# GpSimd's first sum of a slot behind the slot's logits, and VectorE's four masked products of a tile together

**Trace summary.** The page is one execution under the profiler, slowest core; times in us unless marked ns, Lnnn a source line. Parts: engine busy times, 40 slices in busy tenths (PEclk is TensorE's granted clock), DMA queues, the critical chain, the costliest instruction groups (busy, mean ns, idle before and its releaser), DMA issues. The chain is left out here.

```text
span 1287.3 us, 16602 instructions
## 1 busy us (share of the span) xinstructions
PE 874.8 (68%) x3888; PEld 371.5 (29%) x3888; DVE 1106.8 (86%) x2386; ACT 672.4 (52%) x1546; POOL 825.8 (64%) x454
## 2 busy tenths in 40 slices
PE   7792579465885578655795658856687468957554
PEld 3341234132331224212341323313243123413111
DVE  4624898998989899898989989898998999897994
ACT  5351357552674447553485536654376444855553
POOL 5959865678657766667656786577675877632002
PEclk9896799687995889877997879959898779969667
DMA  6857467755586556665567555866557746443550
GB/s 221 287 169 304 154 227 278 287 211 222 172 340 222 212 204 244 262 249 205 208 262 284 202 229 199 314 224 245 205 207 268 280 171 246 163 163 131 202 189 34
DMA packets 48647, 286.31 MB, mean 222 GB/s; under 512 B 5408, under 2 KB 7584, under 8 KB 21920
## 3 DMA queue, kind: packets, MB, share of 16 engines
q1 hardware_dynamic: 48560, 285.50, 60.1%
HBM read 281.28 MB, written 4.19 MB: 222 GB/s over the span
## 5 line engine op out<-in xcount | busy, mean ns | idle before, releaser
L707 ACT ACTIVATE exps<-adjt,low 128x512 f32<-128x512 f32 x512 | 337.8, 688 | 174.9 <-DVE adjt L505 174.7
L313 POOL TENSOR_TENSOR k_rows<-pair 128x1024 f32<-128x1024 f32 (+1 forms) x192 | 370.9, 1941 | 27.7 <-PE work L828 19.9
L924 PE MATMUL acc<-adjt,weighed 128*64 128x512 f32 x1024 | 302.2, 724 | 119.4 <-ACT weighed L718 119.2
L505 DVE SCALAR_TENSOR_TENSOR adjt<-adjt,dst,exps 128x512 f32<-128x512 f32 x512 | 361.6, 743 | 19.8 <-ACT exps L707 15.5
L495 DVE CUSTOM_DVE_ANT_0 adjt<-adjt,src_row 128x2048 f32<-128x2048 f32 x128 | 335.8, 2623 | 38.1 <-issue 23.0
L322 POOL TENSOR_TENSOR deg_inv<-deg,minus_half 128x1 f32<-128x1 f32 x128 | 189.7, 1483 | 169.1 <-DVE deg L470 169.0
L456 DVE CUSTOM_DVE_ANT_0 k_rows<-k_rows,gate 128x1024 f32<-128x1024 f32 (+1 forms) x192 | 260.5, 1380 | 29.6 <-POOL k_rows L313 24.8
L849 PE MATMUL acc<-k_rows,scaled 128*64 128x512 f32 (+3 forms) x640 | 184.2, 585 | 50.8 <-ACT scaled L633 50.8
L849 PE MATMUL acc<-left,scaled 128*64 128x512 f32 (+3 forms) x576 | 159.0, 540 | 39.6 <-ACT scaled L633 39.5
L623 ACT ACTIVATE left<-work 128x512 f32<-128x512 f32 (+3 forms) x288 | 147.6, 517 | 45.5 <-PE work L828 34.7
L828 PE MATMUL work<-cst,k_rows 128*128 128x128 f32 x960 | 147.4, 288 | 24.8 <-ACT left L623 11.1
(11 more groups left out here) (63 smaller groups left out, 815.9 us busy)
## 6 DMA issues: line engine op xcount, KB each, us to landing
adjt<-adj_t SPq DMA_DIRECT2D x128, 1024.0 KB, 5.1
pair<-adj_pairs SPq DMA_DIRECT2D x80, 1024.0 KB, 5.2
pair<-adj_pairs SPq DMA_DIRECT2D x16, 896.0 KB, 5.0
pair<-adj_pairs SPq DMA_DIRECT2D x16, 768.0 KB, 6.1
pair<-adj_pairs SPq DMA_DIRECT2D x16, 640.0 KB, 4.0
pair<-adj_pairs SPq DMA_DIRECT2D x16, 512.0 KB, 3.7
pair<-adj_pairs SPq DMA_DIRECT2D x16, 384.0 KB, 3.3
x_in<-x_rows SPq DMA_DIRECT2D x8, 512.0 KB, 6.5
```

What stands on the lines that cost most here:

```text
L313: nc.gpsimd.tensor_tensor(k_rows[:, at:at + w], p[:, 0:w], p[:, w:2 * w], ALU.add).then_inc(s_sum, 1)
L505: nc.vector.scalar_tensor_tensor(a, a, dst[:, j:j + 1], exps[:, (q % 2) * CHUNK:(q % 2 + 1) * CHUNK], ALU.is_lt, ALU.mult, part_sum[:, 4 * ...
L707: nc.scalar.activation(exps[:, (q % 2) * CHUNK:(q % 2 + 1) * CHUNK], adjt[j % ADJT_SLOTS][:, q * CHUNK:(q + 1) * CHUNK], ACT.Exp, bias=low ...
L924: m = pe.matmul(chunk_of(acc1, q), weighed[j % 2][:, :], adjt[j % ADJT_SLOTS][:, q * CHUNK:(q + 1) * CHUNK], start=(j == 0), stop=False)
```

**Timings so far.**

| | before |
|---|---|
| time, median of 3 runs | 1288.72 us (1288.13 to 1291.39) |
| span of the profiled execution | 1287.3 us |
| VectorE (DVE) busy | 1106.8 us, 86% |
| TensorE (PE) busy | 874.8 us, 68% |
| GpSimd (POOL) busy | 825.8 us, 64% |
| ScalarE (ACT) busy | 672.4 us, 52% |
| mean granted TensorE clock | 0.844 |

**Task.**

```python
# layer 0
h  = relu(layernorm(x))
Ws = 0.5 * (W + swapaxes(W, -1, -2))
K  = Ws * sigmoid(U @ U.T)
d  = rsqrt(maximum(K.sum(-1), 1e-12))
x  = x + w_scale * einsum('bnm,bmc->bnc', K * d[:, :, None] * d[:, None, :], h)
# layer 1
h  = relu(layernorm(x)) @ Wl
lh = leaky_relu(h, 0.2)
e  = (lh @ a[:64])[:, :, None] + (lh @ a[64:])[:, None, :]
dj = 0.8 * adj + 0.2 * e
att = softmax(where(dj > 0, dj, -1e12), axis=1)
x  = x + relu(einsum('bij,bjo->bio', att, h))
```

**Modification.** GpSimd waits for the logits of tile j of graph b before the sums of the first row of slot j, and before each of the sums ahead. VectorE makes the masked products of chunks 2 and 3 right behind those of chunks 0 and 1, and the K products of the slot's first row only then, ahead of those of its second row. The work is otherwise the same.

```diff
-            def row(b, r, units):
+            def row(b, r, units, after_logits=None):
 
                 if r >= 2:
                     invert_degree(b, r - 2)
+                if units and after_logits is not None:
+                    pool.wait_ge(s_t, after_logits)
                 for n in units:
                     sum_unit(b, n)
...
                     if l0:
-                        for r in ROWS_AT.get(j, []):
-                            row(b + 1, r, SUM_IN.get(r, []))
+                        rows = ROWS_AT.get(j, [])
+                        for r in rows:
+                            row(b + 1, r, SUM_IN.get(r, []), TILES * b + j + 1 if r == rows[0] else None)
...
                     if more:
                         for n in SUMS_AHEAD_AT.get(j, []):
+                            pool.wait_ge(s_t, TILES * b + j + 1)
                             sum_unit(b + 2, n)
...
                     if l0 and j == J_NORM:
                         variance(2 * (b + 1) + 1)
-                    if rows:
-                        make_k(b + 1, K_IN.get(rows[0], []))
                     if j == TILES - 1:
                         flags(b)
                     masked(b, j - 1, (2, 3))
-                    for r in rows[1:]:
+                    for r in rows:
                         make_k(b + 1, K_IN.get(r, []))
```

**Effect.** New time over old: 1.0048, so close to no change.

The changed kernel takes 1295.97 us (median of 5 runs, 1295.35 to 1297.89) where the kernel before took 1290.66 us beside it (median of 5 runs too, the three of above among them, 1288.13 to 1292.31). The ratio is 1.0048, with a 95% interval of 1.0035 to 1.0061: slower by half a per cent, where 1284 us and a gain were forecast. The profiled execution has a span of 1294.3 us against 1287.3.

What follows compares the result with a forecast made beforehand. VectorE, 86% busy, was taken as the bound. Per graph, 4.2 us of gain less 3.3 us of cost left 0.9 us, times 8 about 7 us, shaded to 5: 1284 us, range 1268 to 1302.

Steps and rivals of the forecast that it cites:

- The cost of the uncovered exponentials: VectorE, tiles 3 and 5 to 8: without the covering K product it stands about 0.4 us in each, 2.0 us per graph.
- Fewer collisions of K products: Tiles 1 and 2: with masked products put together, a sum runs beside them unblocked; gain about 1.7 us per graph.
- Fewer collisions of logits: Tiles 9 to 15: GpSimd's wait stops sums made ahead from holding logits; gain 2.5 of 5.3 us lost per graph.
- The later K row: K comes some 1.4 us later; the degree already waiting 2.20 us for the transposed row waits about 1.3 us more.
- the strongest case against it: TensorE and ScalarE get rows late; degrees wait 1.5 us in two further tiles per graph, 24 us more, about 1307 us.
- The chance of 0.32 on slower: Whole kernel: slower by over 0.3% had chance 0.32, against 0.45 for faster by over 0.3% and 0.23 for within 0.3%.

**Why the prediction was wrong.**

A slot is the stretch from one logits operation of VectorE to the next, 16 of them per graph; slots 1 to 9 also carry the rows of layer 0. A collision is time by which a VectorE operation is held while GpSimd runs a sum or another operation of its own.

The main cause of the half per cent: VectorE's new order costs about 1.1% and GpSimd's waits give back about 0.8%. With the order alone the kernel took 1306.92 us (ratio 1.0111, 1.0076 to 1.0146), with the waits alone 1281.37 us (ratio 0.9916, 0.9886 to 0.9946), with both 1295.97 us (ratio 1.0048). The order costs because the K product that used to stand between the masked products covered ScalarE's exponentials of chunks 2 and 3. With it moved away, VectorE waits 45.8 us for exponentials in place of 15.5, 44.9 us with the order alone and 19.2 us with the waits alone. Against those 30.3 us stand 22.5 us less of K products and 6.0 us less of logits, counting both parts.

**What bounds the kernel.** The prediction took VectorE as the bound and its held-up operations as the thing to win. Right in the accounting: VectorE's busy time fell by 23.5 us. It was half of the truth, for the row path through TensorE and ScalarE has no slack to give. With ScalarE's exponentials moved ahead of its row work in the changed kernel, the wait for them fell by 30.6 us, the wait of degrees for transposed rows rose by 29.9, and the kernel was slower still, at 1310.96 us. The same move in the kernel before removed only 2.2 us of wait for exponentials, and the degrees waited 31.4 us more.

**The cost of the uncovered exponentials: the term that failed.** The prediction named this mechanism and put 2.0 us per graph on it (0.4 us in each of five slots). It measured 3.60 us: 0.41, 0.61, 0.93, 0.75, 0.69 and 0.21 us in slots 2, 3, 5, 6, 7 and 8. In all the wait for exponentials grew by 4.26 us per graph; most of the rest is 0.57 in slot 15, where no K product stands and where the waits alone or the order alone bring as much, so it is not this mechanism and its cause stays open. The size in slot 6 could be read from the slot of before. VectorE's K product of 0.82 us already had 0.18 us of wait behind it, so the exponentials came 1.0 us after the second masked product, and with nothing between the wait had to be about 0.9, where it measured 0.92. The prediction had that row and took about half of the growth.

**Fewer collisions of K products.** The forecast was 1.7 us per graph, in slots 1 and 2. The trace has 2.80 us, but 0.05 and 0.36 us in those two slots, 1.36 in slot 4 and 0.86 in slot 5. In slot 2 the first K product left its collision with a sum, but the second row's met the move of `x1`, another GpSimd operation, for longer. In slot 4 the new order does nothing, since its first row has no K product in the slot. There the gain came from GpSimd's wait, as it shifted two starts so that the K product came first by 0.04 us, and 1.0 of the 1.36 us went into the next logits. The prediction had let the wait change nothing in tiles 1 to 8, because the power of the degree would hold the sums off anyway; in slot 4 of the kernel before the power was done early and the sum started 0.48 us behind the start of the logits. So the total of gains came near its forecast (3.60 us of 4.2) partly by luck.

**Fewer collisions of logits.** The forecast was 2.5 of 5.3 us per graph; 0.80 came. The prediction laid the whole excess to sums. Of 5.97 us, only the 1.41 in slot 10 came from a sum that the change holds back. In slots 9, 13 and 15 the sum is one that belongs to the slot before: its condition, the logits of its own slot, is long true, and it starts 0.3 to 1.3 us ahead of the next ones. In slot 12 an add of layer 0 is in the way. So 1.05, 0.78 and 0.91 us stay in slots 9, 13 and 15, and 0.88 in slot 12. These lines of GpSimd and VectorE in slot 13 of the changed kernel show it; the logits would take 2.29 us.

```profile
703.39 2.35 POOL L313 TENSOR_TENSOR k_rows<-pair 128x1024 f32<-128x1024 f32 x1
```

```profile
704.69 3.20 DVE L499 CUSTOM_DVE_ANT_0 adjt<-adjt,src_row 128x2048 f32<-128x2048 f32 x1
```

Slot 5 added 0.99: its logits are held by the sum that the K product of slot 4 now holds up.

**The later K row.** The forecast was 1.3 us more of wait for the degree in slot 8, and as the strongest case against it degrees that wait 1.5 us more in two further slots. The degree's wait moved from slot 8 (-0.52 us) to slot 7 (+0.50), and its total stayed where it was, at 34.7 us, so this term of the cost came to nothing. The late rows are real all the same. ScalarE waits 56.5 us for transposes instead of 34.7, and with the old order put back in slots 3, 6 and 7 the kernel took 1292.14 us, 0.4% less than the changed one where about 1% was expected, and the degree in slot 7 waited 1.27 us in place of 0.53. TensorE still stood 1.68 us for a late K product in slot 5, which is the likely reason; it was not tested by itself. There a shorter wait for exponentials came back in part as a longer one for a degree.

**The sum.** Forecast: 4.2 us of gain and 3.3 us of cost per graph. Measured in the slots: 3.60 us of gain and 4.26 us of added wait for exponentials (3.60 of it in the slots whose K product moved; that the two figures are equal is chance). A net of 0.9 us per graph was the difference of two terms four times its size, and the largest term of the cost was 2.0 us where 3.60 came, against a row already at hand. So in the profiled execution gain and cost of the slots that the change touches come out even, and nearly all of the remaining 0.66 us per graph is the wait in slot 15, whose cause is open. The sign of the pair is therefore less well explained than the sign of each part. The chance of 0.32 on slower was too low for that. About 1.7 us of the profiled loss lie ahead of the first logits, where the instructions are the same; what they come from stays open.

**What to carry to other kernels.**

An operation that stands between two halves of a ping-pong is cover for the engine that fills the buffers. Before moving it, add its length to the wait that is left behind it. Where a wait was left, the sum is about the new wait (0.82 + 0.18 us here, and 0.92 measured); where none was left it is only the most that it can be (in slot 3 K products of 1.22 and 0.42 us were moved away and the new wait is 0.61). The saving by fewer collisions has to be larger. When a change has two parts, sum each per slot; here one part alone was 0.8% faster and the pair was slower. Where the wait disappears by giving another engine a new order, look one and two slots later for it.

**What the runs showed of the hardware.**

VectorE's K products and GpSimd's sums exclude each other per instruction, and which one loses hangs on the start. The same 1024-column K product took 1.22 us when it started 0.04 us ahead of GpSimd's sum, and 2.81 us when it started 0.37 us behind it. The Trainium skill ("SBUF — State Buffer", "Who interferes with whom") says that a VectorE instruction with two SBUF inputs and a GpSimd instruction that reads SBUF share one port pair as an exclusive lock, and that the order of issue decides who blocks. The trace agrees, in both directions: in the first case the sum was held to 3.14 us, where it takes 2.10 when it comes first.

Masked products, one of whose inputs is in PSUM, run beside GpSimd's sums undisturbed: 743 and 744 ns on average over 512 of them in the two kernels, and none of those beside a sum took over 0.75 us. The same section of the Trainium skill says that a VectorE instruction with at most one SBUF input does not contend, outside the modes that use both ports; the trace agrees.

A power of one column on GpSimd takes 0.55 us alone, and 2.59 to 2.64 us in the 43 cases per kernel in which it starts during a logits operation. These lines of GpSimd and ScalarE in slot 6 of the changed kernel show what follows from it; the logits start at 653.07.

```profile
653.13 2.64 POOL L322 TENSOR_TENSOR deg_inv<-deg,minus_half 128x1 f32<-128x1 f32 x1 [2.54 <-DVE deg L474]
```

```profile
655.80 0.35 ACT L635 ACTIVATE scaled<-x_norm,deg_inv 128x64 f32<-128x64 f32 x1 [0.35 <-POOL deg_inv L322]
```

The scaled row waits 0.35 us for the power, and the exponentials of chunks 2 and 3, for which VectorE then waits 0.92 us, stand behind that row. So a part of that wait has its root in VectorE's own logits; how large a part was not measured.
